# Graph-convolution stages of a four-layer graph network: elu in other parts, layer norm in the last stage

**Trace summary.** The page is one execution under the profiler, slowest core; times in us unless marked ns, Lnnn a source line. Parts: engine busy times, 40 slices in busy tenths (PEclk is TensorE's granted clock), DMA queues, the critical chain, the costliest instruction groups (busy, mean ns, idle before and its releaser), DMA issues. The chain is left out here.

```text
span 8443.0 us, 84766 instructions
## 1 busy us (share of the span) xinstructions
PE 4919.1 (58%) x17596; PEld 3773.2 (45%) x17597; DVE 3896.9 (46%) x6977; ACT 964.9 (11%) x2667; POOL 5496.4 (65%) x5858
## 2 busy tenths in 40 slices
PE   4355564555563666666666666666466666455554
PEld 3244353444442554545545455454344554344443
DVE  5566675666665222252222522225322236466666
ACT  2000003000003000010000100001233323100003
POOL 5777744777724777757777577774677760777770
PEclk8677787777776887888878888778677787777776
DMA  5444423444425443344433444333433334444442
GB/s 174 133 119 117 117 78 115 118 117 117 119 60 153 134 126 105 105 129 132 131 105 105 126 132 135 105 105 106 123 105 105 105 97 129 132 121 118 118 118 65
DMA packets 494196, 982.27 MB, mean 116 GB/s; under 512 B 121599, under 2 KB 297531, under 8 KB 493378
## 3 DMA queue, kind: packets, MB, share of 16 engines
q0 software_dynamic: 277184, 753.08, 32.5%
q1 hardware_dynamic: 148701, 170.03, 6.6%
q10 hardware_dynamic: 68080, 56.84, 2.1%
HBM read 889.06 MB, written 97.65 MB: 117 GB/s over the span
## 5 line engine op out<-in xcount | busy, mean ns | idle before, releaser
L1578 POOL DMA_INDIRECT l1aa_messages<-table,l1aa_index x784 | 741.1, 945 | 465.3 <-issue 238.5
L1578 POOL DMA_INDIRECT l2a_messages<-table,l2a_index x784 | 741.2, 945 | 277.7 <-issue 238.5
L1578 POOL DMA_INDIRECT l1ba_messages<-table,l1ba_index x784 | 741.3, 946 | 249.0 <-issue 238.5
L1578 POOL DMA_INDIRECT l1ca_messages<-table,l1ca_index x784 | 741.2, 945 | 248.9 <-issue 238.5
L1205 POOL DMA_INDIRECT l3a_messages<-table_h,l3a_index x782 | 745.0, 953 | 238.2 <-issue 237.0
L1205 POOL DMA_INDIRECT l0ba_messages<-table_h,l0ba_index x782 | 744.3, 952 | 238.2 <-issue 237.6
L1205 POOL DMA_INDIRECT l0aa_messages<-table_h,l0aa_index x782 | 743.4, 951 | 238.2 <-issue 238.2
L1742 PE MATMUL l2a_sums<-l2a_messages,l2a_member 128*128 x1952 | 611.6, 484 | 418.7 <-ACT l2a_messages L1626 415.1
L1742 PE MATMUL l1aa_sums<-l1aa_messages,l1aa_member 128*128 x1952 | 586.4, 462 | 456.4 <-SPq L1587 451.4
L1742 PE MATMUL l1ba_sums<-l1ba_messages,l1ba_member 128*128 x1952 | 584.5, 462 | 365.6 <-SPq L1587 361.5
L1742 PE MATMUL l1ca_sums<-l1ca_messages,l1ca_member 128*128 x1952 | 582.9, 460 | 366.6 <-SPq L1587 360.7
(11 more groups left out here) (646 smaller groups left out, 6974.9 us busy)
## 6 DMA issues: line engine op xcount, KB each, us to landing
table<-l_acc SPq DMA_DIRECT2D x10, 1280.0 KB
l2b_xin<-table SPq DMA_DIRECT2D x100, 128.0 KB, 2.0
l1aa_messages<-table,l1aa_index POOLq DMA_INDIRECT x784, 2.8
l1ba_messages<-table,l1ba_index POOLq DMA_INDIRECT x784, 2.8
l1ca_messages<-table,l1ca_index POOLq DMA_INDIRECT x784, 2.8
l2a_messages<-table,l2a_index POOLq DMA_INDIRECT x784, 2.8
l0aa_messages<-table_h,l0aa_index POOLq DMA_INDIRECT x782, 2.8
l0ba_messages<-table_h,l0ba_index POOLq DMA_INDIRECT x782, 2.8
```

The lines of the kernel that those rows point to most:

```text
L1578: pool.indirect_dma_start(out=ring4[:, g % ROUND, j, 0:D], out_offset=None, in_=table, in_offset=bass.IndirectOffsetOnAxis(ap=index[:, g * ...
```

**Starting point.**

| | us |
|---|---|
| median of 3 runs | 8444.41 |
| lowest and highest run | 8444.17, 8446.78 |
| the profiled execution | 8444.54 |
| its span from first to last instruction | 8443.0 |

**Reference program.**

```python
def _graph_conv(x, src, dst, W_rel, b, W_root):
    agg = jax.ops.segment_sum(x[src], dst, num_segments=N)
    return agg @ W_rel + b + x @ W_root
...
h = jax.nn.elu(_graph_conv(x, src, dst, W1_rel, b1, W1_root))
h = jax.nn.elu(_graph_conv(h, src, dst, W2_rel, b2, W2_root))
h = jax.nn.elu(_graph_conv(h, src, dst, W3_rel, b3, W3_root))
...
x = _layernorm(x + _L1_gnn_ref(x, edge_index, ...), axis=-1)
```

**Change tried.**

`graph_conv_phase` is rewritten, and `layernorm_phase` is no longer called behind the third stage.

- All streams are written out for the 50 tiles, without a loop. `y`, `low`, `aggT` and `t_ps` have three buffers, `y_ps` four, `root` and `res` eight slots.
- elu is formed as Relu(y) + (Exp(min(y, 0)) - 1). Relu runs on ACT into a new tile `high`; DVE takes min(y, 0) and one `scalar_tensor_tensor` that subtracts 1 and adds `high`. PE issues the transpose of tile t + 2 ahead of the product of tile t.
- In the third stage POOL adds `res` to `high`, DVE's last operation writes straight to `acc`, and SP loads `res` behind `root`.
- The third stage also does the layer norm. The 50 tiles are cut into groups of 16, 18 and 16 (`SEGS`). After a group's statistics DVE computes mean and variance, ACT the root, DVE the factors. ACT then normalizes the rows of the first two groups, one a tile beside its other work; DVE normalizes the last group after the loop. SP stores the first group when it has come to the loads of tile 44, the others in halves after the loop.

```diff
+            def elu_parts(t):
+                act.wait_ge(y_summed, t + 1)
+                if t >= 3:
+                    act.wait_ge(y_made, t - 2)
+                act.activation(high[:, t % 3, :], y[:, t % 3, :], ACT.Relu).then_inc(high_made, 1)
                 act.wait_ge(low_made, t + 1)
-                act.activation(low[:, s, :], low[:, s, :], ACT.Exp).then_inc(exp_made, 1)
+                act.activation(low[:, t % 3, :], low[:, t % 3, :], ACT.Exp).then_inc(exp_made, 1)
...
+            def root_of_var(n):
+                a, b = SEGS[n]
+                act.wait_ge(var_made, n + 1)
+                act.activation(var[:, a:b], var[:, a:b], ACT.Sqrt, bias=eps[:]).then_inc(root_made, 1)
...
+            for i in range(NTP + 2):
+                if i < NTP:
+                    take(i)
+                if i >= 2:
+                    elu_parts(i - 2)
+                if normal:
+                    for n, (a, b) in enumerate(SEGS[:2]):
+                        if i == b + 5:
+                            root_of_var(n)
+                        if i == b + 7:
+                            act.wait_ge(norm_ready, n + 1)
+                            to_norm += range(a, b)
+                    if to_norm:
+                        norm(to_norm.pop(0))
+            if normal:
+                for t in to_norm:
+                    norm(t)
+                root_of_var(2)
...
             for t in range(NTP):
-                multiply(t)
                 if t + 2 < NTP:
                     turn(t + 2)
+                multiply(t)
...
-                dve.tensor_scalar(low[:, b, :], low[:, b, :], -1.0, None, op0=ALU.add).then_inc(lowered, 1)
-                dve.wait_ge(lowered, t + 1)
...
+                dve.scalar_tensor_tensor(to, low[:, t % 3, :], -1.0, high[:, t % 3, :],
+                                         op0=ALU.add, op1=ALU.add).then_inc(y_made, 1)
...
+            BEHIND = 2 if normal else 1
+            for i in range(NTP + BEHIND + 1):
+                if i < NTP:
+                    start(i)
+                if 0 <= i - BEHIND < NTP:
+                    finish(i - BEHIND)
+                if i < NTP:
+                    below(i)
+                if normal:
+                    if i >= 3:
+                        dve.wait_ge(y_made, i - 2)
+                        ins = dve.bn_stats(row_stats[:, i - 3, :], acc3[:, i - 3, 0:D])
+                    for n, (a, b) in enumerate(SEGS):
+                        if i == b + 2:
+                            st(ins)
+                            statistics(n)
+                        if i == b + 5:
+                            factors(n)
+            if normal:
+                factors(2)
+                for t in range(*SEGS[2]):
+                    dve.tensor_scalar(acc3[:, t, 0:D], acc3[:, t, 0:D], var[:, t:t + 1], mean[:, t:t + 1],
+                                      op0=ALU.mult, op1=ALU.add).then_inc(last_normed, 1)
...
+                if normal:
+                    pool.wait_ge(high_made, t + 1)
+                    pool.wait_ge(res_loaded[t % SLOTS], (t // SLOTS + 1) * 16)
+                    here = high[:, t % 3, :]
+                    pool.tensor_tensor(here, here, res[:, t % SLOTS, :], ALU.add).then_inc(with_res, 1)
```

More of the change, by code:

```diff
@@ L2300, in graph_conv_phase @@
 def graph_conv_phase(nc, k, name, acc, root_dram, w_rel, table_out, residual, row_stats):
+    normal = residual is not None
+    SLOTS = 8
+    SEGS = ((0, 16), (16, 34), (34, NTP))
     with ExitStack() as ctx:
@@ L2326, in _, with store_rows @@
                 sp.dma_start(w_sb[:, c, :], w_rel[c * P:(c + 1) * P, :]).then_inc(w_in, 16)
[L2328 to L2333, removed]
+            def store_rows(a, b):
+                rows = table_out[a * P:b * P, :].rearrange("(t p) d -> p t d", p=P)
+                sp.dma_start(rows, acc3[:, a:b, 0:D]).then_inc(x_stored, 16)
@@ new lines, in _ @@
+            for t in range(NTP):
+                if t >= SLOTS:
+                    sp.wait_ge(y_summed, t - SLOTS + 1)
+                sp.dma_start(root[:, t % SLOTS, :], root_dram[t * P:(t + 1) * P, :]).then_inc(loaded[t % SLOTS], 16)
+                if normal:
+                    if t >= SLOTS:
+                        sp.wait_ge(with_res, t - SLOTS + 1)
+                    sp.dma_start(res[:, t % SLOTS, :], residual[t * P:(t + 1) * P, :]).then_inc(res_loaded[t % SLOTS], 16)
+                if normal and t == NTP - 6:
+                    sp.wait_ge(normed, SEGS[0][1])
+                    store_rows(0, SEGS[0][1])
@@ new lines, in norm @@
+            def norm(t):
+                here = acc3[:, t, 0:D]
+                act.activation(here, here, ACT.Identity, scale=var[:, t:t + 1], bias=mean[:, t:t + 1]).then_inc(normed, 1)
+            to_norm = []
+            for i in range(NTP + 2):
[12 more added lines that the diff above has]
+                        norm(to_norm.pop(0))
@@ L2371, in _, with start @@
             for t in range(NTP):
-                multiply(t)
                 if t + 2 < NTP:
                     turn(t + 2)
+                multiply(t)
         @block.vector
         def _(dve):
-            def start(t, s, first):
-                b = s % 2
+            st = Steps(dve, dv)
+            st(dve.memset(eps[:], EPS))
+            def start(t):
                 dve.wait_ge(summed, t + 1)
[L2381 to L2384, removed]
+                dve.wait_ge(loaded[t % SLOTS], (t // SLOTS + 1) * 16)
+                if t >= 3:
+                    dve.wait_ge(y_made, t - 2)
+                dve.tensor_tensor(y[:, t % 3, :], y_ps[t % 4][:, 0:D], root[:, t % SLOTS, :], ALU.add).then_inc(y_summed, 1)
@@ L2385, in start, with below, finish @@
+            def below(t):
                 dve.wait_ge(y_summed, t + 1)
-                dve.tensor_scalar(low[:, b, :], y[:, b, :], 0.0, None, op0=ALU.min).then_inc(low_made, 1)
-            def finish(t, s, first):
-                b = s % 2
+                dve.tensor_scalar(low[:, t % 3, :], y[:, t % 3, :], 0.0, None, op0=ALU.min).then_inc(low_made, 1)
+            def finish(t):
                 dve.wait_ge(exp_made, t + 1)
-                dve.tensor_scalar(low[:, b, :], low[:, b, :], -1.0, None, op0=ALU.add).then_inc(lowered, 1)
-                dve.wait_ge(lowered, t + 1)
[L2393 to L2397, removed]
-                else:
[L2399 to L2409, removed]
+                if normal:
+                    dve.wait_ge(with_res, t + 1)
+                    to = acc3[:, t, 0:D]
+                else:
+                    dve.wait_ge(high_made, t + 1)
+                    if t >= 4:
+                        dve.wait_ge(stored[t % 4], t // 4 * 16)
+                    to = y_out[:, t % 4, :]
@@ L2764, in rest @@
                 graph_conv_phase(nc, k, f"{name}c", acc, root_dram, w_rel, table_out, residual, row_stats)
-                if residual is not None:
-                    layernorm_phase(nc, k, f"{name}n", acc, table_0, None, row_stats)
             with_acc(name, rest)
```

102 lines of the change are left out of this document (65 added, 37 removed).

**After the run.** New time over old: 0.9884, so faster.

| | before | after |
|---|---|---|
| median of 4 runs, us | 8445.6 | 8347.17 |
| lowest and highest | 8444.17, 8447.66 | 8344.37, 8353.73 |
| profiled execution, its span | 8444.54, 8443.0 | 8344.37, 8342.6 |

The changed kernel takes 0.9884 of the time before (95% interval 0.9872 to 0.9896): 98.4 us by the medians, 100.2 by the profiled executions. The forecast was 8353.

What follows compares the result with a forecast made beforehand. VectorE was taken to bound the three dense stages. The terms -20.9 (a), -18.8 (b), -37.6 (c's loop) and -13.8 (c's end) sum to -91.1 us, from 8444.4 to 8353 us, range 8330 to 8400.

Steps and rivals of the forecast that it cites:

- The bound and the loop of a and b: Stages a and b: VectorE bounds before; then the min, Exp, final operation loop sets 1.20 us a tile, saving 20.9 and 18.8.
- Three buffers end the wait of the add: Stages a and b: a third buffer frees the next add from waiting for the last tile's final operation; no separate size.
- Relu free of a table load, at Exp's price: ScalarE's new Relu: no table load charged, taken at Exp's 0.42 us, 0.33 from start to start.
- The loop of c: Third stage, first to last add: 22 tiles at 1.35, 27 at 1.45, plus groups and Sqrt switches: 75 us against 112.6.
- rival POOL in series: Stage c: GpSimd's residual add runs in series with VectorE, 2.13 us a tile, 8388 us in all; chance 0.17.
- The small groups: Stage c's loop: two inserted groups of nine small VectorE operations, 2.0 us each, 4.0 together.
- two tiles of lag take up about 2: Stage c's loop: each Sqrt table switch costs ScalarE 3.0 us, the lag hides about 2, leaving 2.0 for both.
- The clock rival: TensorE granted 1.2 GHz instead of 2.4: 2.2 us a tile in all three loops, 8490 us in all; chance 0.03.
- The end: Stage c, last add to next phase: 18.4 us against 32.2, saving 13.8, as only 16 rows remain after the loop.
- The 1.3 us a tile that uncovered stores would set: Stages a and b: GpSimd's stores stay hidden in four slots; without that cover they would set about 1.3 us.
- slow hand-overs: Hand-overs cost more: 1.40 us a tile in a and b, 1.65 plus 6 in c, 8386 us in all; chance 0.15.
- TensorE as the bound: TensorE alone bounds: 1.09 us a tile in a and b, 66 us for c's loop, 8333 us in all; chance 0.15.

Runs made afterwards that it cites:

- ab_two_buffers: Changed kernel with two buffers instead of three for y, low and high in dense stages a and b: 8347.51 us (one run).
- ab_no_relu: Changed kernel with -1 and max kept on VectorE and no ScalarE Relu in stages a and b: 8391.42 us, ratio 0.9937.
- c_stats_between: Changed kernel with stage c's row statistics moved from behind min to between the final operation and min: 8357.43 us (one run).
- c_no_switch: Changed kernel with Identity in place of the square root, so no table is loaded in stage c: 8357.83 us, ratio 0.9880.
- norm_after: Changed kernel with the final operation two tiles behind in all stages and all rows normalized on VectorE behind c's loop: 8340.78 us, ratio 0.9878.
- norm_after_shared: As norm_after, but ScalarE normalizes two rows of five and VectorE the other three: 8341.02 us.

**Why the prediction was right, and where its terms were off.**

**The bound and the loop of a and b** held. VectorE carried these stages before, and the Exp loop between VectorE and ScalarE carries them now. The term was mis-sized: 1.20 predicted, 1.11 measured. The prediction gave 0.1 for the hand-over from Exp and its two waits; in the steady tile the final operation starts 0.03 us after Exp ends. That is 0.07; the other 0.02 are spread over the rest. Over 98 steps this is 6.9 us of the sum, all in the kernel's favour.

**"Three buffers end the wait of the add"** was a reason that the number does not rest on: with two buffers the new order gives the same 1.11 (ab_two_buffers).

**Relu free of a table load, at Exp's price**: 0.418 us, no load at its line. Five loads lie in c, three at the Sqrt and two at the Exp behind one; the sixth is that of a's first Exp. The groups of ScalarE (us and mean ns of one):

```profile
L2378 ACT ACT_TABLE_LOAD x3 | 3.8, 1283 | 0.1
L2383 ACT ACT_TABLE_LOAD x3 | 3.8, 1283 | 0.1
```

ab_no_relu shows what max and -1 on VectorE would cost here: 0.41 us a tile, more than the prediction's 0.21 to 0.32. The rule of the Trainium skill, "ScalarE: Activation LUTs", rules for kernel authors, which has relu on VectorE, is against the measurement in this kernel, and the measurement decides, though row for row the rule stands (0.29 for min, 0.42 for Relu).

**The loop of c** came out near its sum, 74.5 to 76.8 against 75, by luck: its errors cancel. A plain tile was put at 1.35 and is 1.20: steps of 0.32, 0.34, 0.20 and 0.34 make up 1.20 where 1.26 was taken, and the 0.1 for contention with GpSimd was not paid there. The norm tiles are 1.40, not 1.45, and ScalarE binds them as said; in them the final operation does pay, 0.58 to 0.66 us for 0.42, but in ScalarE's shadow. (27 tiles in the loop and eight rows behind it make 35; there are 34 rows, 26 in the loop.) GpSimd's add takes 0.729 us, 0.65 predicted:

```profile
L2514 POOL TENSOR_TENSOR l1cc_high<-l1cc_high,l1cc_res 128x256 f32<-128x256 f32 x50 | 36.4, 729 | 57.2 <-ACT l1cc_high L2376 57.2
```

The argument against the rival POOL in series, that add and statistics leave it a window of its own length, is what the runs showed for the plain tiles. These two take 0.66 us from start to start, and in c_stats_between, where the window is split, the tile pays. Against that, two terms came out too small. The small groups were put at 2.0 each, 4.0 together, and cost 6.1 in c_no_switch: the seven operations 2.0 and 2.5 (adds 3.22 and 3.66 apart where a plain step is 1.20), the two behind the root 0.8 each time (1.99 and 2.02 apart). And the table loads of two roots in the loop cost 4.0 to 6.1 us and not 2.0. The failed step is "two tiles of lag take up about 2": the lag covers VectorE, but the copy for TensorE stands in the same queue as the loads, TensorE stops for 3.5 us, and then runs at the lower clock for a while (granted clock 0.50). In c_no_switch the small operations alone stopped it for 2.1 us at this place, and the clock stayed at 1.00. The clock rival was priced for the whole loop and dismissed; in small it did occur, behind each root.

norm_after closes the account of c's loop behind its first four steps, which take 5.2 to 6.3 us in these runs: 54.1 there, 6.1 for the small groups, 21 steps at the pace of norm tiles by 0.20 = 4.3 (the other norms stand beside the steps of the groups): 64.5, what c_no_switch measured. The loads bring it to 68.5 to 70.6 in the six executions that have c as changed.

**The end** was right: 18.8 for 18.4. What the prediction did not do is set this gain against its price. By its own terms the norm inside the loop cost 2.7 + 4.0 + 2.0 = 8.7 us and saved 13.8. Measured, it costs 14.4 to 16.5 behind the first four steps (54.1 to 68.5 and 70.6) and saves 12.4 (31.2 to 18.8). So the half of the change that moves the layer norm loses about 2 to 4 us. Beside norm_after in the same group it is 2.7 (93.2 against 90.5), of which 0.8 lie in the first four steps; the six executions with c as changed take 93.2 to 95.6. The gain of stage c comes from the other half. With one group instead of two the move gains 1.5 to 2.3 us on norm_after (89.0 and 88.2 against 90.5), and next to nothing on norm_after_shared (88.8).

**The rest.** The 100 us of the first comparison held 4 us of scatter. The 1.3 us a tile that uncovered stores would set does not follow from its terms (0.43, 0.3 and 2.5 us over four slots are 0.8); nothing rested on it. The rivals of slow hand-overs and of TensorE as the bound were both wrong, the second only just: 1.08 against 1.11. What stays open is the 0.08 us between min and Exp in ab_no_relu.

**What to carry to other kernels.**

Where two engines hand work back and forth within a tile, add up that loop, and not only each engine's share; an operation taken out of the loop was worth its whole step here. Before a table load is put into a busy loop, look at what else stands in that engine's queue and who waits for it: here its price was TensorE's stop and its lower clock after it. And when a change has two halves, price each by itself: the sum was right here while one half lost time.

**What was not expected of the hardware.**

VectorE's operation over only 16 elements, normally 0.18 us, took 0.56 when GpSimd's add had started 0.20 us ahead of it, and ended just behind it (5778.07 and 5778.04). VectorE, then GpSimd, in the changed kernel:

```profile
5777.51 0.56 DVE L2480 SCALAR_TENSOR_TENSOR l1cc_mean<-l1cc_mean,l1cc_var 128x16 f32<-128x16 f32 x1
...
5777.31 0.73 POOL L2514 TENSOR_TENSOR l1cc_high<-l1cc_high,l1cc_res 128x256 f32<-128x256 f32 x1 [2.00 <-ACT l1cc_high L2376]
```

So the two do not share, the later one waits for the end of the earlier one, whatever its size; the min with its single input waited as well. What is left to run after GpSimd's end depends on the size of the operation and hardly varies: in c_stats_between each min held up ended 0.15 us behind it, each final operation 0.28 to 0.29. A GpSimd add held up by one of these ended 0.58 to 0.59 behind VectorE. The Trainium skill, "SBUF — State Buffer", who interferes with whom, says this of the port pair that both use, an exclusive lock held for the whole instruction; the trace agrees, with 0.56 in place of 0.18 and 0.80 in place of 0.27.

A switch of tables showed nothing beyond its load: Exp ended at 5775.04, the load ran from 5775.06 for 1.28 us, and the root started at 5776.35. The Trainium skill, "ScalarE: Activation LUTs", what ACT_TABLE_LOAD costs, adds a drain of about 1.38 us to each switch; in this trace there is no room for it, and the measurement decides.
